# Splitting a quarter of the single-product units of a two-layer graph kernel, and moving its gate weights, its dense layer and its accumulators

**Profile.** How to read it: one execution, slowest core, us unless ns; L and a number is a source line. 1 busy time by engine, 2 the same in 40 slices (tenths; PEclk the granted TensorE clock), 3 DMA queues, 4 the chain that set the end, 5 groups by cost and what they waited for, 6 DMA issues and landing times.

```text
span 1791.2 us, 17027 instructions
## 1 busy us (share of the span) xinstructions
PE 1677.7 (94%) x5312; PEld 988.4 (55%) x5312; DVE 1262.9 (71%) x1085; ACT 301.5 (17%) x401; POOL 575.2 (32%) x906
## 2 busy tenths in 40 slices
PE   5589999999999999999999999999899989999985
PEld 2234455555666677677777777775344444344442
DVE  3466767767877778788787878786667656666664
ACT  0000001111221223223233333331000000000000
POOL 0021331240340422404041423183154364444433
PEclk9799999999999999999999999999999999999998
DMA  9999999989988978978787677778999999999993
GB/s 225 207 271 282 302 266 253 262 236 256 244 238 229 241 216 220 241 190 236 203 214 209 184 201 186 194 188 230 265 262 296 285 278 290 255 291 289 263 292 85
DMA packets 483882, 428.82 MB, mean 239 GB/s; under 512 B 62224, under 2 KB 480912, under 8 KB 483792
## 3 DMA queue, kind: packets, MB, share of 16 engines
q1 hardware_dynamic: 240192, 210.08, 45.2%
q10 hardware_dynamic: 239280, 205.85, 42.9%
q0 software_dynamic: 4320, 11.80, 2.0%
HBM read 419.40 MB, written 8.13 MB: 239 GB/s over the span
## 4 chain that ended last, share of the span: by engine, by line
PE 76%; DMA 11%; ACTq 6%; DVE 2%; issue 2%; SPq 1%; POOL 1%; ACT 0%; POOLq 0%
PE acc L296 56%; PE acc_z L296 19%; DMA a_full<-adj 11%; ACTq L270 4%; PE fin L342 2%; ACTq L399 2%; DVE a_full L421 1%; SPq L270 1%; DVE a_lo L426 1%; DMA x_full<-x 1%; DVE agg L451 0%; SPq L279 0%; POOL sq L235 0%; DMA y_out<-y 0%; ACT act_out L387 0%
## 5 line engine op out<-in xcount | busy, mean ns | idle before, releaser
L421 DVE STREAM_TRANSPOSE a_full<-a_full 128x1024 f32<-128x1024 f32 (+1 forms) x800 | 969.2, 1217 | 456.9 <-DMA a_full<-adj 454.7
L296 PE MATMUL acc<-a_full,x_full 128*128 128x512 f32 x2176 | 963.5, 601 | 68.2 <-DVE a_full L421 32.5
L296 PEld LDWEIGHTS acc<-a_full,x_full 128*128 128x128 f32 x2176 | 415.5, 193 | 579.5 <-issue 510.5
L359 ACT ACTIVATE a_hi<-a_full 128x1024 fp32r<-128x1024 f32 x240 | 248.6, 1058 | 578.9 <-PE acc L296 274.7
L426 DVE TENSOR_TENSOR a_lo<-a_full,a_hi 128x1024 fp32r<-128x1024 f32 x240 | 307.7, 1282 | 50.7 <-ACT a_hi L359 49.2
L524 POOL DMA_DIRECT2D partial<-part x15 | 10.0, 666 | 633.7 <-ACT part L373 633.7
L296 PE MATMUL acc<-a_hi,x_lo 128*128 128x512 f32 x480 | 201.6, 420 | 2.3 <-ACT a_hi L359 2.3
L296 PE MATMUL acc_z<-a_lo,z_hi 128*128 128x512 f32 x480 | 193.7, 404 | 3.4 <-DVE a_lo L426 3.3
L296 PE MATMUL acc<-a_lo,x_hi 128*128 128x512 f32 x480 | 192.4, 401 | 0.0
L296 PE MATMUL acc_z<-a_hi,z_lo 128*128 128x512 f32 x480 | 192.3, 401 | 0.0
L296 PE MATMUL acc_z<-a_hi,z_hi 128*128 128x512 f32 x480 | 192.0, 400 | 0.0
(11 more groups left out here) (59 smaller groups left out, 531.2 us busy)
## 6 DMA issues: line engine op xcount, KB each, us to landing
a_full<-adj SPq DMA_DIRECT2D x1536, 128.0 KB, 5.2
a_full<-adj ACTq DMA_DIRECT2D x1536, 128.0 KB, 6.0
x_full<-x SPq DMA_DIRECT2D x64, 64.0 KB, 7.6
a_full<-adj SPq DMA_DIRECT2D x64, 64.0 KB, 3.9
a_full<-adj ACTq DMA_DIRECT2D x64, 64.0 KB, 4.3
partial<-part POOLq DMA_DIRECT2D x15, 256.0 KB, 5.8
part<-partial POOLq DMA_DIRECT2D x15, 256.0 KB, 6.3
y_out<-y POOLq DMA_DIRECT2D x60, 64.0 KB, 4.9
```

The source lines that it names most:

```text
L296: return nc.tensor.matmul(dst, left, right, start=start, stop=False, skip_group_check=True)
L359: nc.scalar.activation(a_hi[:, pair % NHI], pair_of(a_full, unit), ACT.Copy).then_inc(hi_done, 1)
L421: nc.vector.transpose(place, place).then_inc(turned, 1)
```

**Timings so far.**

| what | value |
|---|---|
| median of 3 runs (lowest, highest) | 1797.8 us (1795.47, 1798.19) |
| profiled execution, its own time | 1793.28 us |
| its span | 1791.2 us |
| PE busy / DVE / ACT / POOL | 1677.7 (94%) / 1262.9 (71%) / 301.5 (17%) / 575.2 us (32%) |
| bytes moved, mean rate | 428.82 MB, 239 GB/s |
| highest rate in a fortieth of the span | 302 GB/s |
| share of time of 16 DMA engines, ScalarE's queue and SyncE's | 45.2% and 42.9% |
| the dense layer's matmuls, busy (count) | 38.0 us (256) |
| issue of the 16 transfers of `w_in` on ScalarE's queue, first and last start | 16.9 us and 46.3 us |
| one of those issues, least / median / most | 742 / 1859 / 3138 ns |
| PE busy in the first 50 us and the second | 24.07 and 29.15 us |
| PE busy and moved bytes, 500 to 600 us | 100.00 us, 238 GB/s |
| PE busy, DVE busy and moved bytes, 1100 to 1200 us | 100.00 us, 84.46 us, 184 GB/s |

**Task.**

```python
def _L0_gnn_ref(X, A_hat, w, W_agg):
    agg = jax.nn.relu(jnp.matmul(jnp.matmul(A_hat, X), W_agg))
    s = jax.nn.sigmoid(w)[:, None]
    return s * agg + (1.0 - s) * X

def _L1_gnn_ref(features, adj, weight):
    support = jnp.matmul(features, weight)
    adj_norm = adj / jnp.sum(adj, axis=1, keepdims=True)
    return jax.nn.relu(jnp.matmul(adj_norm, support)) + EPS

x = _layernorm(x + _L0_gnn_ref(x, adj, L0_gnn_w, L0_gnn_W_agg), axis=-1)
x = _layernorm(x + _L1_gnn_ref(x, adj, L1_gnn_weight), axis=-1)
```

**Modification.** Of every pair of column blocks that is not "both", the first two units of the odd block are now split: three fp32r products (features low x matrix high, high x high, high x low) in place of one fp32 product. Their feature parts are made by ScalarE and GpSimd for the first layer and are already there for the second. High parts lie in one contiguous piece for each unit. The gate weights' transfers go from ScalarE's queue to GpSimd's. The features are loaded ahead of the group that needs them, half on each queue. The dense layer comes 11 units after a job's end. Second-layer jobs turn through four accumulators.

```diff
-DENSE_AT = 6
-RELU_AT = 9
-TAIL = 12
+DENSE_AT = 11
+RELU_AT = 14
+TAIL = 16
...
+def split_alone(c, t):
+    return c % 2 == 1 and t < 2
...
         self.both = not group.second and c < group.r
+        self.split = self.both or split_alone(c, t)
...
-    split = [unit.u for unit in units if unit.both and unit.t % 2 == 0]
+    split = [unit.u for unit in units if unit.split and unit.t % 2 == 0]
...
-        a_hi = sb("a_hi", [P, NHI, STRIPS, 2 * Q], F32R)
+        a_hi = sb("a_hi", [P, NHI, 2, B], F32R)
...
-        acc = ps("acc", [P, 2, B])
-        acc_z = ps("acc_z", [P, 2, B])
+        sums = ps("sums", [P, 4, B])
...
+        def acc(j):
+            return sums[:, j % 4 if jobs[j][0] else j % 2, :]
+        def acc_z(j):
+            return sums[:, 2 + j % 2, :]
...
+        def load_x(queue, g, half):
+            for c in g.cols:
+                for q in (2 * half, 2 * half + 1):
+                    queue.dma_start(x_full[q * Q:(q + 1) * Q, c], x_rows[c // 4, c % 4, q]
+                                    ).then_inc(x_loaded[c], 16)
...
             for g in groups:
+                if g.n < NB // 2:
+                    load_x(sp, g, 0)
                 load_half(sp, g, 0)
-                if g.n < NB // 2:
-                    for c in g.cols:
-                        load_x(c)
...
+                    if j == 0 and unit.split:
+                        pe.wait_ge(x_split, c // 2 + 1)
...
+                left_hi, left_lo = (z_hi, z_lo) if g.second else (x_hi, x_lo)
+                product(dst, left_lo[:, c, t, :], hi, start=start)
+                product(dst, left_hi[:, c, t, :], hi)
+                if unit.both:
...
-                product(dst_z, z_hi[:, c, t, :], lo)
-                product(dst, x_hi[:, c, t, :], lo).then_inc(mul_done, 1)
+                if unit.both:
+                    product(dst_z, z_hi[:, c, t, :], lo)
+                product(dst, left_hi[:, c, t, :], lo).then_inc(mul_done, 1)
...
             for g in groups[:NBUF]:
+                load_x(act, g, 1)
                 load_half(act, g, 1)
...
-            for S in range(NB // 4):
-                for q in range(4):
-                    act.dma_start(w_in[q * Q:(q + 1) * Q, 4 * S:4 * S + 4], w_rows[S, q],
-                                  allow_slow_non_contiguous=True).then_inc(w_loaded, 16)
-            for u in range(NU + TAIL):
+            for u in range(-HI_AHEAD, NU + TAIL):
                 if u in loads_at:
+                    if loads_at[u].n < NB // 2:
+                        load_x(act, loads_at[u], 1)
                     load_half(act, loads_at[u], 1)
+                if (u + 8) % 8 == 3 and (u + 5) // 4 + 1 < NB:
+                    high_x((u + 5) // 4 + 1)
...
             wide_zero = zero[:, :].unsqueeze(2).to_broadcast([P, UT, D])
+            for S in range(NB // 4):
+                for q in range(4):
+                    pool.dma_start(w_in[q * Q:(q + 1) * Q, 4 * S:4 * S + 4], w_rows[S, q],
+                                   allow_slow_non_contiguous=True).then_inc(w_loaded, 16)
...
             pool.wait_ge(weights_loaded, 48)
...
+            for c in range(1, NB, 2):
+                pool.wait_ge(x_high, c // 2 + 1)
+                g.tensor_tensor(x_lo[:, c, 0:2], x_full[:, c, 0:2], x_hi[:, c, 0:2].bitcast(F32),
+                                ALU.subtract).then_inc(x_split, 1)
```

More of the change, by code:

```diff
@@ L179, in build @@
         mul_done = sem("mul_done")
+        x_high = sem("x_high")
+        x_split = sem("x_split")
         x_loaded = [sem(f"x_loaded{c}") for c in range(NB)]
@@ L220, in pair_of, with high_of @@
             rows = a[:, g.n % NBUF, 0:size].rearrange("p (s k) -> p s k", s=STRIPS)
-            return rows[:, :, unit.at * Q:(unit.at + 2) * Q]
+            return rows[:, :, unit.at * Q:(unit.at + 2) * Q].rearrange("p s (t k) -> p t s k", t=2)
+        def high_of(pair):
+            return a_hi[:, pair % NHI].rearrange("p t (s k) -> p t s k", s=STRIPS)
+        def acc(j):
+            return sums[:, j % 4 if jobs[j][0] else j % 2, :]
+        def acc_z(j):
+            return sums[:, 2 + j % 2, :]
         def out_dense(j, t):
@@ L276, in _ @@
         def _(sp):
-            def load_x(c):
-                for q in range(4):
-                    sp.dma_start(x_full[q * Q:(q + 1) * Q, c], x_rows[c // 4, c % 4, q]
-                                 ).then_inc(x_loaded[c], 16)
             for g in groups:
+                if g.n < NB // 2:
+                    load_x(sp, g, 0)
                 load_half(sp, g, 0)
-                if g.n < NB // 2:
-                    for c in g.cols:
-                        load_x(c)
             r = jobs[-1][1]
@@ L301, in multiply @@
                 j = g.job
-                dst, start = acc[:, j % 2, :], u == first_unit[j]
-                if start and j >= 2:
+                dst, start = acc(j), u == first_unit[j]
+                if start and 2 <= j < NB + 2:
                     pe.wait_ge(agg_ready, j - 1)
-                if not unit.both:
-                    if unit.at == 0 or t == 0:
+                if start and NB + 2 <= j < NB + 4:
+                    pe.wait_ge(part_ready, NB - 1)
+                if start and j >= NB + 4:
+                    pe.wait_ge(agg_ready, j - 3)
+                if t % 2 == 0:
+                    if j == 0:
+                        pe.wait_ge(x_loaded[c], 64)
+                    if j == 0 and unit.split:
+                        pe.wait_ge(x_split, c // 2 + 1)
+                    if g.second:
+                        pe.wait_ge(z_ready, z_order.index(c) + 1 if c < NB - 1 else NB)
+                if not unit.split:
+                    if t % 2 == 0:
                         pe.wait_ge(turned, UT * (g.n + 1))
[L308 to L311, removed]
                     product(dst, x_full[:, c, t, :], unit_of(a_full, unit), start=start
@@ L315, in multiply @@
                 pair = split_at[u - t % 2]
-                hi = a_hi[:, pair % NHI, :, (t % 2) * Q:(t % 2 + 1) * Q]
+                hi = a_hi[:, pair % NHI, t % 2, :]
                 lo = unit_of(a_lo, unit)
-                dst_z, start_z = acc_z[:, j % 2, :], u == first_z[j]
-                if t == 0:
+                if unit.both and t == 0:
                     pe.wait_ge(row_out, c + 1)
@@ L322, in multiply @@
                     pe.wait_ge(hi_done, pair + 1)
[L323 to L328, removed]
+                left_hi, left_lo = (z_hi, z_lo) if g.second else (x_hi, x_lo)
+                product(dst, left_lo[:, c, t, :], hi, start=start)
+                product(dst, left_hi[:, c, t, :], hi)
+                if unit.both:
+                    dst_z, start_z = acc_z(j), u == first_z[j]
+                    if start_z and j >= 3:
+                        pe.wait_ge(part_ready, j - 2)
+                    product(dst_z, z_lo[:, c, t, :], hi, start=start_z)
+                    product(dst_z, z_hi[:, c, t, :], hi)
                 if t % 2 == 0:
                     pe.wait_ge(lo_done, pair + 1)
-                product(dst_z, z_hi[:, c, t, :], lo)
-                product(dst, x_hi[:, c, t, :], lo).then_inc(mul_done, 1)
+                if unit.both:
+                    product(dst_z, z_hi[:, c, t, :], lo)
+                product(dst, left_hi[:, c, t, :], lo).then_inc(mul_done, 1)
             def dense_layer(j):
@@ L358, in high, with high_x @@
                     act.wait_ge(mul_done, split[pair - NHI] + 2)
-                nc.scalar.activation(a_hi[:, pair % NHI], pair_of(a_full, unit), ACT.Copy
+                nc.scalar.activation(high_of(pair), pair_of(a_full, unit), ACT.Copy
                                      ).then_inc(hi_done, 1)
+            def high_x(c):
+                act.wait_ge(x_loaded[c], 64)
+                nc.scalar.activation(x_hi[:, c, 0:2], x_full[:, c, 0:2], ACT.Copy).then_inc(x_high, 1)
             def aggregate(j):
@@ L368, in aggregate @@
                     act.wait_ge(dense_done, j - 1)
-                nc.scalar.activation(agg[:, j % 2, :], acc[:, j % 2, :], ACT.Copy).then_inc(agg_ready, 1)
+                nc.scalar.activation(agg[:, j % 2, :], acc(j), ACT.Copy).then_inc(agg_ready, 1)
                 if r >= 1:
@@ L372, in aggregate @@
                         act.wait_ge(part_stored[r % 2], 16 * ((r - 1) // 2))
-                    nc.scalar.activation(part[:, r % 2, :], acc_z[:, j % 2, :], ACT.Copy
+                    nc.scalar.activation(part[:, r % 2, :], acc_z(j), ACT.Copy
                                          ).then_inc(part_ready, 1)
@@ L426, in low @@
                 nc.vector.tensor_tensor(pair_of(a_lo, unit), pair_of(a_full, unit),
-                                        a_hi[:, pair % NHI].bitcast(F32), ALU.subtract
+                                        high_of(pair).bitcast(F32), ALU.subtract
                                         ).then_inc(lo_done, 1)
@@ L446, in aggregate @@
                 if r == 0:
```

(30 more changed lines are left out.)

**Predicted.** TensorE was taken to bound most of the span, with transfers also holding the start and second layer. Gains of 25 (start), 15 (first layer) and 15 (second layer) summed to 55 us, giving 1743 us, between 1705 and 1785.

**Effect.** New time over old: 1.0131, so slower.

The changed kernel took 1819.2 us (median of four, 1812.6 to 1824.8) against 1796.6 us (1790.7 to 1798.2): a ratio of 1.0131, with a 95% interval of 1.0085 to 1.0176. It is slower by 1.3%, and the forecast was faster. The profiled execution spans 1810.6 us.

A forecast was written before the change was run, and what follows sets the result against it.

The forecast's parts named there:

- The start was to give 25 us: Kernel start: two TensorE waits, 23.8 and 24.0 us, are taken away; 25 of these 48 us counted as gain.
- The 23.8 us wait for the fourth group: Start: sixteen gate-weight issues fill ScalarE's queue about 32 us, delaying half the fourth group's load; this transpose wait goes.
- the 24.0 us for features: Start: TensorE's waits for late features, 24.0 us, claimed to be taken away.
- the issuing of the gate weights on GpSimd: Start: GpSimd must issue gate weights before splitting the first group's features, so only 25 of 48 us counted.
- The first layer's split was to give 15 us: First layer: 144 split units save 26 us on TensorE; 15 counted, as early jobs are near the transfers' limit.
- The price of a split unit: TensorE, both layers: three fp32r products at 0.235 us each cost 0.70 us a unit, saving 0.18 against 0.886.
- The second layer was to give 15 us: Second layer: later dense layer removes most of 24.2 us sum waits, 9.9 us at the beginning may shrink; 15 us counted.
- The split's zero: Second layer: the split saves 26 us on TensorE but brings little there, as the transfers limit.
- The reason given for the zero: Second layer: transfers run at 279 GB/s; 2 MB per 6.7 us would ask 313, more than any slice shows.
- VectorE's 6.1 us of work for a group: Single groups: four times 1.217 plus 1.28 us a pair asks VectorE for 6.1 us of TensorE's 6.7.
- strongest way to the other side: VectorE's subtraction behind three transposes frees buffers late: 0.8 us per roughly 70 second-layer groups, likewise early first-layer jobs; about 1810 us.
- one chance in ten: Whole kernel: chance 0.10 that the change is slower, against 0.86 faster and 0.04 within 0.2%.

**Why the prediction was wrong.**

**The main cause.** The subtraction that makes the second layer's low parts was placed behind three transposes of the next group in VectorE's order. TensorE could not finish a group until most of the next one's 2 MB had landed, and the group's buffer, one of three, came free that much later. TensorE waited 113.8 us for low parts, against 3.3 us before. In the second layer, where 84.0 us of this lie, all its waits together grew from 44.4 to 86.9 us, and the layer took 599.4 us in place of 556.1. With the subtraction and its high part moved two units earlier, and not an instruction more or less, the second layer took 549.7 us and the kernel 1755.1 us (ratio to the kernel before 0.9792, 0.9754 to 0.9830); with the subtraction two units later, behind all four transposes, it took 1930.4 us (1.0768, 1.0722 to 1.0814).

**The start was to give 25 us, by gate weights and features that no longer held up the first loads.** The first job ended 16.5 us earlier. The mechanism was right and the size too large. The 23.8 us wait for the fourth group went. Of the 24.0 us for features, 16.3 were the first wait of all, for the first bytes to land; that cannot go, and it shows as 18.3 us afterwards. And 12.0 us for the features' low parts came in. That price I had foreseen with the wrong reason, the issuing of the gate weights on GpSimd: this was done by 11.8 us, but GpSimd's program then waits for the dense layers' weights, the last transfers in ScalarE's queue, which landed at 34.3 us. The Trainium skill ("DMA: Bandwidth & Descriptors", section "Rules for kernel authors") says that spreading transfers over issuing engines gives no bandwidth and only saves issue time; the trace agrees with the second half, as what went away here is about 32 us of issues on ScalarE's queue; the first half no run here tests.

**The first layer's split was to give 15 us.** After the first job the first layer gained 7.4 us: 11.7 us in jobs 7 to 15, where the loads run well ahead (VectorE waited for no transfer from 1100 to 1200 us), and a loss of 4.3 us in jobs 1 to 6, where they do not. The loss goes with the same order on VectorE: jobs 1 to 6 took 388.3 us with the subtraction two units earlier, 395.8 as changed and 421.1 with it two units later. How much of the gain is the split's is open, as no run left the first layer whole: the 50 split units of jobs 7 to 15 account for about 9 us at 0.18 us each, and with the dense layer back at six units these jobs gained 17.1 us. The price of a split unit was right: three fp32r products in a row take 0.70 us in the trace (1572.94 to 1573.64 us), as 3 x 0.235 had said.

**The second layer was to give 15 us, from the later dense layer, and nothing from the split.** The split's zero is the step that failed. The layer lost 43.3 us. With the second layer's units whole and all else as changed it took 544.5 us, 11.6 less than before; so the 15 us, for the dense layer with whatever else of the change acts there, were nearly right (no run divides the 11.6 us further), and the split, set at zero, cost 599.4 - 544.5 = 54.9 us. That the split brings nothing there was right only for a well-placed one: with it the kernel took 1755.1 us, without it 1757.2. The reason given for the zero, that a group every 6.7 us would ask for 313 GB/s, more than any slice of the trace before shows, does not hold as a limit: the changed kernel moved 336 GB/s from 17 to 32 us and 313 from 1310 to 1320 us. Why a well-placed split gains nothing stays open.

**How the step failed.** I compared amounts: VectorE's 6.1 us of work for a group with TensorE's 6.7, and as precedent the late first layer, where TensorE stays full beside a VectorE at 84%. But there a group lasts some 11 us (8 units of 6 products at 0.235 us) and the transfers run at 184 GB/s, below the 279 of the second layer, so that the next group has landed by the time VectorE's order comes to it. In the second layer loads come just in time, and an instruction behind a transpose waits for a transfer. VectorE stood idle for 321 us in the changed kernel because transfers had not landed; it did not lack time, its order made it wait. The prediction did name this mechanism as its strongest way to the other side, at about 0.8 us in each of some 70 groups and 1810 us; the split cost 54.9 us over 72 groups, 0.76 us each, and the kernel took 1819.2 us. So the prediction had the mechanism and its size; what was wrong was leaving it out of the sum and giving it one chance in ten.

**Order is not everything.** With the subtraction moved five units earlier, ahead of all the next group's transposes, and its high part five earlier too, TensorE's wait for low parts was 10.0 us, and the kernel still took 1826.3 us. Two queues with a fixed order stood in the way: VectorE waited 209 us for high parts that ScalarE had just begun, and at the groups of four units the high part stood ahead of load issues in ScalarE's queue. With the high part ten units ahead and the subtraction six, the kernel took 1792.5 us, so the early high part alone accounts for about 37 of the 71 us between 1826.3 and 1755.1; the rest goes with the earlier subtraction. Part of both prices may be TensorE's clock: the mean granted clock of the second layer was 0.91 and 0.93 in these two runs, and 0.95 where the kernel took 1755.1 us. That a load issue queued behind the high part is what costs those 37 us was read from the order of ScalarE's records and from where the time is lost; no run separated it.

**The later dense layer.** Put back to six units, with everything else as changed, the kernel took 1807.4 us (ratio 1.0086, 1.0046 to 1.0127), which overlaps the change's 1.0131 (1.0085 to 1.0176). It is not the cause. Whether it costs a little over the whole kernel is open; in first-layer jobs 7 to 15 the one trace without it is about 5 us shorter.

**A number that misleads.** TensorE's busy time in the second layer is 496.1 us before and 496.2 us after, though 144 units there take 0.18 us less each. The Trainium skill ("Trainium Kernel Development and Optimization", section "Performance Expectations") calls matmul busy time a bad metric for how close a kernel is to its roofline, because matmuls are pipelined. The traces agree that it misleads: in the run with the subtraction two units earlier, with the same products and fewer gaps, it is 482.5 us. The clock has a share in it: the mean granted clock of the second layer was 0.96 before, 0.94 after and 0.95 in that run. After a wait of 3.4 us for a low part, which ended at 1424.03 us, the granted clock of the changed kernel was 0.50 from 1425 to 1427 us, the lower of its two levels (1.2 and 2.4 GHz), and fp32r products then started 0.43 us apart (1424.67 and 1425.10 us) in place of 0.235.

**What to carry to other kernels.**

Before adding an instruction to an engine that works in a fixed order, ask what the instructions ahead of it wait for; if one waits for the next group's transfer, the new one does too, however much idle time the engine shows. Price this as a loop (buffer free, load, the engine's order, last use, buffer free) wherever loads come just in time, and do not take a stage where loads run ahead as a precedent. When moving such an instruction, move it by places in the queue of every engine that it touches, and look at short groups by themselves: a lead counted in units passes more instructions there.

**What the runs showed of the hardware that was not expected.**

The sixteen gate-weight transfers, of 2 KB each and made of four-byte elements, took a median of 1859 ns each to issue on ScalarE's queue, and 651 ns each on GpSimd's:

```profile
L537 POOL DMA_DIRECT2D w_in<-L_gnn_w x16: 651/651/822, 1.3 to 11.1; - x16
```

The two differ in more than the queue: on ScalarE's they were issued behind three groups of matrix loads, on GpSimd's at the very start.
